# A quantized FFN on 32 tokens a core: four column strips, unpacking ahead, and a third of its weight units on GpSimd

### What is the reference?

```python
W[k,n] = scales[g_idx[k],n] * (code4[k,n] - (zero4[g_idx[k],n] + 1))   # 4-bit codes, groups of 128 rows
Wg, Wu = dequant(gate...), dequant(up...)          # 1024 x 2752 each
Wd = dequant(down...)                              # 2752 x 1024
x = x + (silu(ln(x) @ Wg) * (ln(x) @ Wu)) @ Wd
```

### Which lines change?

- The FFN computes the core's own 32 tokens only, with all columns of gate, up and down. The products take four column strips of 32 partitions, each with another quarter of the output columns: gate and up as pieces of 512 and 176 columns in each of four quarters of 688, down as four quarters of 256 columns. Units become 1024, 1024 and 704 columns for a row of codes; down has 24 units of 1024 columns where it had 12. `own` is the identity's columns for the own tokens; the turns, row sums and copies of x and h take 32 columns.
- From unit 12 on, every third unit up to unit 66 (19 of 72) is multiplied by GpSimd: ScalarE copies its codes to bfloat16 and its scales out of PSUM, both double buffered; GpSimd multiplies the two. These units expand into a bank pair of their own, one after another.
- The codes of gate and up are unpacked whole, in four instructions, before the first unit.
- Expansions go 3 for 4 items, at least 3 ahead; five down units are expanded before the gate and up stage ends.
- Seven bfloat16 products of 256 columns stand ahead of the swap in the last layer norm and thirteen behind it; nothing reads them.
- ScalarE runs Silu once on a scratch column after the copy of x, ahead of the first Silu that counts.
- The down codes' transfers read 1.4 MB in place of 0.7 and wait for the last scores of the fifth block, whose buffers they overwrite.

```diff
-IH = INTER // 2
-PIECES = [(0, 459), (459, 459), (918, 458)]
+IQ = INTER // 4
+PIECES = [(0, 512), (512, IQ - 512)]
+S3W = IQ + PIECES[1][1]
...
-OWN = D // 2
+SOWN = S // 2
...
+        scale_sb = [scale_c, cb6(D, F32)]
+        code_sb = [cb6(D), stage.bitcast(BF16)[:, 0:D]]
...
-        PAIR_ITEMS = [(e + 2 * b, m, q) for m in range(2) for e in range(2) for b in range(4) for q in range(3)]
...
+        UNIT_ITEMS = [(e + 2 * b, m, q) for m in range(2) for e in range(2) for b in range(4) for q in range(3)]
...
+        NP, NI = len(UNIT_ITEMS), len(UNIT_ITEMS) + ND
...
-        LEAD, EARLY = 2, 8
...
+        LEAD, EARLY = 3, 5
...
+        POOL_FIRST = 12
+        POOL_UNITS = [i for i in range(POOL_FIRST, NI - 3) if i % 3 == 0]
+        POOL_NO = {i: n for n, i in enumerate(POOL_UNITS)}
+        VEC_NO = {i: n for n, i in enumerate(i for i in range(NI) if i not in POOL_NO)}
...
         def expand_bank(i):
+            if i in POOL_NO:
+                return 2 if i < GATE_FREE else 4
+            return 6 if VEC_NO[i] % 2 == 0 else 0
...
+            sp.wait_ge(sc_done1, 4)
...
+            for n, i in enumerate(POOL_UNITS):
+                if i < NW:
+                    G.wait_ge(w_used, USE_NO[LAST + i // 2])
+                elif i - NW < NP:
+                    G.wait_ge(gu_used, i - NW + 1)
+                G.wait_ge(code_kept, n + 1)
+                G.wait_ge(scale_kept, n + 1)
+                rows = pool_rows(i)
+                G.tensor_tensor(w_slot(i)[0:rows], code_sb[n % 2][0:rows], scale_sb[n % 2][0:rows], ALU.mult
+                                ).then_inc(weight_pool, 1)
...
-                if i == GATE_LEFT:
-                    M.wait_ge(sil_done, 2)
-                before = bank_before(i)
-                if before is not None:
-                    M.wait_ge(weight_made, before + 1)
-                for h in range(2):
-                    if i < NP:
-                        j, m, q = PAIR_ITEMS[i]
-                        (q0, w), r = PIECES[q], slice(64 * (i % 2) + 32 * h, 64 * (i % 2) + 32 * h + 3 * GROUPS[0])
-                        rows, lhs, rhs = P, hot[r, (m * PACK + j) * P:(m * PACK + j + 1) * P], s3[r, m, q0:q0 + w]
-                    else:
-                        t, rows, _, _ = down_tile(2 * (i - NP) + h)
+                if i in POOL_NO:
+                    if POOL_NO[i] >= 1:
+                        M.wait_ge(scale_kept, POOL_NO[i])
+                    if i == GATE_FREE:
+                        M.wait_ge(sil_done, 2)
+                elif VEC_NO[i] >= 2:
+                    M.wait_ge(weight_vec, VEC_NO[i] - 1)
+                b = expand_bank(i)
+                if i < NP:
+                    j, m, q = UNIT_ITEMS[i]
+                    table = slice((m * PACK + j) * P, (m * PACK + j + 1) * P)
+                    for part in range(2 if q == 2 else 1):
+                        w = PIECES[q // 2][1]
+                        c0 = (PIECES[1][0] if q == 2 else 0) + part * w
+                        for h in range(2):
+                            r = slice(64 * (q % 2) + 32 * h, 64 * (q % 2) + 32 * h + 3 * GROUPS[0])
+                            ins = M.matmul(bank(b + h)[:, part * w:(part + 1) * w], hot[r, table], s3[r, m, c0:c0 + w],
+                                           start=True, stop=True, skip_group_check=True)
+                else:
+                    t, rows, _, _ = down_tile(i - NP)
+                    for h in range(2):
                         r = slice(64 * h, 64 * h + 3 * GROUPS[1])
-                        w, lhs, rhs = OWN, hotd[r, t * P:t * P + rows], s3d[r, :]
-                    ins = M.matmul(bank(expand_bank(i) + h)[0:rows, 0:w], lhs, rhs, start=True, stop=True,
-                                   skip_group_check=True)
+                        ins = M.matmul(bank(b + h)[0:rows, :], hotd[r, t * P:t * P + rows], s3d[r, :], start=True, stop=True,
+                                       skip_group_check=True)
                 ins.then_inc(scale_spread, 1)
+
+            def keep_warm(out, n):
+
+                for _ in range(n):
+                    M.matmul(out, identh[:], hot[:, 0:out.shape[1]], start=True, stop=True, skip_group_check=True)
 
...
+            keep_warm(bank(5)[:, 256:512], 7)
             ln_swap(5)
+            keep_warm(bank(WD_BANK)[:, 0:256], 13)
             M.wait_ge(ln_rows, 6)
             for j in range(PACK):
                 for h in range(2):
-                    ins = M.matmul(bank(2 + j // 4)[half(h), j % 4 * S:(j % 4 + 1) * S],
+                    ins = M.matmul(bank(4 + j // 4)[half(h), j % 4 * SOWN:(j % 4 + 1) * SOWN],
                                    ln[half(h), :].rearrange("p (r j) -> p j r", j=PACK)[:, j, :],
-                                   ident[half(h), half(h)], start=True, stop=True, skip_group_check=True)
+                                   own[half(h), tile(h)], start=True, stop=True, skip_group_check=True)
                 if j % 4 == 3:
                     ins.then_inc(xj_done, 1)
             for i in range(NW - 2, NW):
...
-                while expanded < min(NP + EARLY, max(NW + 7 * t // 8, t + LEAD)):
+                while expanded < min(NP + EARLY, max(NW + 2 + 3 * t // 4, t + LEAD)):
                     expand(expanded)
                     expanded += 1
-                M.wait_ge(weight_made, t + 1)
-                if t == NP // 2:
-                    M.wait_ge(weight_made, UP_FREE)
-                if t % 24 in (12, 15, 18):
-                    zero_products(t // 24, t % 24 // 3 - 4)
-                j, m, q = PAIR_ITEMS[t]
-                _, w = PIECES[q]
-                for jh in range(2):
-                    ins = M.matmul(gu_bank(m, q)[half(jh), 0:w], xT[:, j, :], w_slot(t)[:, jh, 0:w], start=(j == 0),
+                j, m, q = UNIT_ITEMS[t]
+                if q == 0:
+                    continue
+                if q == 1:
+                    made(M, t - 1)
+                made(M, t)
+                if t == 2:
+                    M.wait_ge(xs_ready, 2)
+                if t == NP // 2 + 1:
+                    M.wait_ge(scale_kept, pools_below(GATE_FREE))
+                if t % 24 in (13, 17):
+                    zero_products(m, q - 1)
+                for c in range(4):
+                    w = w_four(t)[:, c % 2, c // 2] if q == 2 else w_pair(t - 1 + c // 2)[:, c % 2]
+                    ins = M.matmul(gu_bank(m, q - 1)[tile(c), 0:w.shape[1]], xT[:, j, 0:SOWN], w, start=(j == 0),
                                    stop=(j == PACK - 1), skip_group_check=True)
-                ins.then_inc(gu_used, 1)
-            for i in range(expanded, NP + EARLY + 1):
+                ins.then_inc(gu_used, 3 - q)
...
+                while expanded < min(NI, NP + max(EARLY + 2 + 3 * u // 4, u + LEAD)):
                     expand(expanded)
                     expanded += 1
-                M.wait_ge(weight_made, NP + u // 2 + 1)
-                for ch in range(2):
-                    M.matmul(bank(DOWN_BANK)[half(ch), 0:256], hT[0:rows, n, half(jh)],
-                             w_slot(NP + u // 2)[0:rows, u % 2, ch * 256:(ch + 1) * 256], start=False, stop=False,
-                             skip_group_check=True)
+                made(M, NP + u)
+                for d in range(4):
+                    M.matmul(down_block[tile(d)], hT[0:rows, n, tile(c)],
+                             w_slot(NP + u)[0:rows, d * 256:(d + 1) * 256], start=False, stop=False, skip_group_check=True)
...
+            def keep_codes(i):
+                n = POOL_NO[i]
+                A.wait_ge(unpacked, unpackings(i))
+                if n >= 2:
+                    A.wait_ge(weight_pool, n - 1)
+                A.copy(code_sb[n % 2][0:pool_rows(i)].rearrange("p (b n) -> p b n", b=2), operands(i)[1]).then_inc(code_kept, 1)
+
+            def keep_scale(i):
+                n = POOL_NO[i]
+                A.wait_ge(scale_spread, i + 1)
+                A.copy(scale_sb[n % 2][0:pool_rows(i)].rearrange("p (b n) -> p b n", b=2), scale_of(i)).then_inc(scale_kept, 1)
+
+            for i in POOL_UNITS[0:2]:
+                keep_codes(i)
+                keep_scale(i)
+
+
             ln_root(5)
             A.wait_ge(xj_done, 1)
-            A.copy(xT[:, 0:4, :], bank(2)[:, 0:256].rearrange("p (j t) -> p j t", j=4)).then_inc(xj_act, 1)
-            for q, (q0, w) in enumerate(PIECES):
-                A.wait_ge(gu_used, NP // 2 - 2 + q)
-                A.activation(sil[:, q0:q0 + w], gu_bank(0, q)[:, 0:w], ACT.Silu).then_inc(sil_done, 1)
-            for b in (0, 2):
-                A.wait_ge(ht_done, b + 1)
-                A.copy(hT[:, 4 * b:4 * b + 4, :], bank(b).rearrange("p (n c) -> p n c", n=4)).then_inc(ht_act, 1)
+            A.copy(xT[:, 0:4, 0:SOWN], bank(4)[:, 0:P].rearrange("p (j t) -> p j t", j=4)).then_inc(xj_act, 1)
+            A.activation(mx_lat[:, 0:1], mx_lat[:, 0:1], ACT.Silu)
+
+            for i in POOL_UNITS[2:]:
+                if i == GATE_FREE:
```

(51 more changed lines are left out.)

187 lines of the change are left out of this document (105 added, 82 removed).

### What did one profiled run look like?

How to read it: one execution, slowest core, us unless ns; L and a number is a source line. 1 busy time by engine, 2 the same in 40 slices (tenths; PEclk the granted TensorE clock), 3 DMA queues, 4 the chain that set the end, 5 groups by cost and what they waited for, 6 DMA issues and landing times.

```text
span 492.3 us, 7023 instructions; the slowest of 8 cores (485.3 to 492.3 us)
## 1 busy us (share of the span) xinstructions
PE 445.6 (91%) x2935; PEld 215.8 (44%) x2957; DVE 262.3 (53%) x432; ACT 131.2 (27%) x258; POOL 59.4 (12%) x80
## 2 busy tenths in 40 slices
PE   2797999999999998999999969999967769989997
PEld 1473745737444335555555623333412133222263
DVE  2578264495440125655555351037744785888751
ACT  3474123313021144544444310243201010010000
POOL 0000000000018757862000000000000000000000
PEclk9899999999999999999999989999999978999999
DMA  7999999257199999995444578999999910000000
GB/s 198 338 337 294 345 341 347 98 179 250 45 314 293 310 326 337 343 352 184 171 172 172 184 263 261 317 350 342 345 345 347 350 50 1 2 0 0 1 1 11
DMA packets 17858, 109.75 MB, mean 223 GB/s; under 512 B 3459, under 2 KB 3875, under 8 KB 5387
## 3 DMA queue, kind: packets, MB, share of 16 engines
...
HBM read 109.17 MB, written 0.13 MB: 222 GB/s over the span
## 4 chain that ended last, share of the span: by engine, by line
PE 73%; DMA 12%; DVE 10%; ACT 2%; issue 1%; SPq 1%; DVEq 0%
PE ps L184 24%; DMA ring<-in_stream 12%; PE ps L981 8%; PE ps L311 8%; PE ps L314 7%; PE ps L810 6%; PE ps L800 3%; PE ps L734 3%; PE ps L923 3%; PE ps L1012 2%; DVE ring L1506 2%; DVE ring L1329 1%; DVE region_a L298 1%; PE ps L964 1%; PE ps L754 1%
## 5 line engine op out<-in xcount | busy, mean ns | idle before, releaser
L184 PE MATMUL ps<-ring,xT 128*64 128x512 f32 (+1 forms) x480 | 106.1, 589 | 1.1 <-ACT xT L241 1.1
L1506 DVE TENSOR_TENSOR ring<-region_a,ps 128x918 f32<-128x918 uint8 (+1 forms) x48 | 52.6, 1109 | 25.7 <-PE ps L923 23.6
L311 PE MATMUL ps<-region_a 128*128 128x256 bf16 x384 | 46.3, 278 | 14.7 <-DVE region_a L298 12.7
L184 PEld LDWEIGHTS ps<-ring,xT 128*64 128x64 f32 x480 | 33.4, 138 | 58.3 <-issue 53.2
L311 PEld LDWEIGHTS ps<-region_a 128*128 128x128 bf16 x384 | 37.8, 100 | 24.2 <-DVE region_a L298 13.2
L981 PE MATMUL ps<-ring,xT 128*64 128x459 f32 (+1 forms) x192 | 46.7, 581 | 0.0
L314 PE MATMUL ps<-region_a 128*128 128x512 bf16 x184 | 45.6, 394 | 0.9 <-issue 0.7
L184 PE MATMUL ps<-ring,region_b 128*64 128x512 f32 x128 | 30.8, 604 | 9.8 <-DMA ring<-in_stream 9.8
L1149 ACT CAST region_a<-ps 128x512 bf16<-128x512 f32 (+1 forms) x48 | 21.4, 483 | 45.5 <-PE ps L800 45.5
L184 PE MATMUL ps<-ring,region_a 128*64 128x512 f32 x128 | 30.8, 604 | 0.0
L810 PEld LDWEIGHTS ps<-region_b,region_a 128*128 128x128 bf16 (+1 forms) x432 | 24.1, 97 | 14.8 <-issue 9.7
...
...
## 6 DMA issues: line engine op xcount, KB each, us to landing
...
```

Of the source, the lines that this page charges most:

```text
L184: ins = M.matmul(out[half(h), 0:n], lhs(c * kts + k), w[:, k, h * n:(h + 1) * n], start=(first and k == 0), stop=(last and k == kts - 1), ...
L311: ins = M.matmul(out[:, hh * 256:(hh + 1) * 256], wkv[w][:, k, head * P:(head + 1) * P], ctxT[a_][:, c % 2, k, :], start=(f and hh == 0), ...
L1506: V.tensor_tensor(w_slot(i)[0:rows, :, 0:w], code, ps[0:rows, expand_bank(i):expand_bank(i) + 2, 0:w], ALU.mult).then_inc(weight_made, 1)
```

### What were the times without the change?

| | us |
|---|---|
| median of 2 runs | 495.52 (493.6 to 497.43) |
| the profiled execution, its time | 494.1 |
| its span, slowest core (core 0) | 492.3 |
| spans of all cores | 485.3 to 492.3 |

### What was expected?

TensorE was taken to bound gate and up, the weight stream the time until 397.06 us. Norm and turns -4.2, gate and up -26.2 and tail +9.3 gave 473 us, 4.4% faster; range 464 to 488.

### What happened to the run time?

Faster: a run takes 2.8% less time than it did.

| | before | changed |
|---|---|---|
| median | 496.03 us (10 runs) | 480.99 us (11 runs) |
| ratio of the times | | 0.9715, 95% interval 0.9688 to 0.9742 |
| profiled execution | 494.1 us, span 492.3 (core 0) | 479.93 us, span 478.1 (core 7) |

What follows compares the result with a forecast made beforehand.

Steps and rivals of the forecast that it cites:

- What bounds: Gate and up stage: TensorE stays the bound, over 90% busy, with the other engines keeping up.
- Price of four strips: Gate and up: four strips as cheap as two, 1.01 us for 512 columns, 0.43 for 176; stage 36.4 instead of 62.6.
- The rival that four strips are two: Gate and up, tail: four strips' passes run two after two, stage 57.4, 500 us in all; chance 0.06.
- GpSimd's and ScalarE's prices: Unit making: 2.14 us for GpSimd's 1024-column product, 1.04 and 1.02 for ScalarE's copies of codes and scales.
- a GpSimd unit of 3.2 us: Rival on unit making: GpSimd's unit takes 3.2 us in place of 2.14, 481 us in all; chance 0.16.
- Unpacking ahead at no cost: Before VectorE's first unit: four gate and up unpackings, 1.6 us each, fall into its idle 12.41 us.
- The norm: Last layer norm: table load right behind ScalarE's copies, root slightly earlier than before, 0.2 us of gain.
- Turns and sums, 3.3 us: Between norm and gate and up: 3.3 us instead of 7.3, by halved columns and fillers holding the clock at 2.4 GHz.
- The tail, 28.0 us: Last gate and up product to the last zero products: 28.0 us, 9.3 more than before, the largest loss.
- The walk: Tail step by step from the last gate and up product: row sums done at 4.8 us, unit 60 at 16.3, end 28.0.
- the walk's 24.8 us without waits: Tail: its end if VectorE were never kept waiting, with 13 units and four unpacks from 6.1 us on.
- the two engines share a port: Rival on GpSimd and VectorE: each GpSimd unit of 2.14 us stops VectorE, 494 us in all; chance 0.05.

Runs made afterwards that it cites:

- e2: Changed kernel with no units by GpSimd and no ScalarE copies of codes and scales, all 72 units by VectorE; 1% slower than the kernel before.
- e5: Changed kernel with ScalarE's root of the last layer norm moved ahead of unit 15's scale copy; norm 3.52 us, ratio 0.966 to the kernel before.
- e12: Changed kernel with the turns loading 64 neighbouring columns instead of every eighth, output not the reference's; turns 1.12 us instead of 2.11 to 2.13.
- e6: Changed kernel plus 12 and 10 filler products in the tail before the products of units 60 and 66; tail 30.68 us, 1.07 less.
- e4: Changed kernel with the six unpackings of the down codes moved ahead into gate and up; ratio 0.9624 to the kernel before.
- e7: Changed kernel with down codes unpacked ahead in gate and up, and tail expansions four units ahead instead of three; tail 24.94 us, ratio 0.9555.

### Why was the prediction right in its direction and short in its size?

- **What bounds.** Right. TensorE is busy 35.75 of 36.71 us in the new stage.
- **Price of four strips.** Right: 1.00 and 0.44 us against 1.01 and 0.43; the stage has 36.30 us as a mean of the cores, 36.4 were forecast. The loss that the Trainium skill's TensorE: Matmul & The Clock Gate (Measured speedup vs the span model) gives for three strips doesn't show with these four: 1.00 us is no more than two strips take by the working.
- **The rival that four strips are two.** Refuted by the same row.
- **GpSimd's and ScalarE's prices** from the lines through smaller shapes: right, 2.15 against 2.14, 1.05 and 1.01 against 1.04 and 1.02. TensorE doesn't wait for GpSimd in gate and up, only 0.96 us for ScalarE's copies. Without the two engines the stage takes 54.87 (e2), half clock included. That the median, 481 us, is the one forecast for a GpSimd unit of 3.2 us is coincidence: the unit takes 2.15.
- **Unpacking ahead at no cost.** Right: four instructions of 1.59 us from 364.69 to 371, ahead of VectorE's first unit at 377.11.
- **The norm.** The position of the table load was right; the sign of the step was not. 0.2 us of gain were forecast (3.94 against 4.14), and as a mean of the cores the norm went from 3.90 to 4.17. Four cores of the kernel before have 3.5, as e5 has with the load out of the way: the load's place costs 0.65 us. And beside GpSimd's product VectorE's normalising takes 0.74 us instead of 0.55.
- **Turns and sums, 3.3 us.** Wrong: 4.44 as a mean, 4.17 where the clock was held. Halved columns were taken for halved time, and the pace of the turns was set by the weight loads' reading: 4.17 against 3.18 in e12, 1 us. The rest is the clock, which the fillers held on three of eight cores.
- **The tail, 28.0 us: the term of the sum that was mis-sized.** It measured 31.8. The walk's order was right, its waits stand where it put them (unit 60 ready 17.4 us behind the last gate and up product against 16.3, unit 66 25.4 against 22.5). Missing were the unpackings' stretch by GpSimd (the four behind the last gate and up product take 0.68 + 1.23 + 1.98 + 1.74 = 5.6 us, the walk had 2.8) and the clock behind TensorE's waits, 1.07 us (e6): 3.9 together, where 3.8 were missing. The clock's part is shown by e6. That unpackings lie on the path is shown by e4 at full clock (30.68 to 27.04); but e4 takes them out whole, so that the stretch costs just 2.8 there is argued, not shown. The walk's 4.8 us to the first down product were met (4.79) by luck: the row sums took 1.5 us and not 2.2, and the step ahead of them 3.3 and not 2.6, for a fifth unpacking, at 441.20, that GpSimd stretched. Nor is e7's 24.94 the walk's 24.8 us without waits: that sum holds four unpackings, 2.8 us, which e7 has made before the tail, so some 3 us of waits are left in e7. I had weighed that the two engines share a port against a row with one operand in PSUM and dropped it for all; it held for unit products and not for the unpacking, a tensor_scalar from SBUF to SBUF.
- **What stays open.** Why the fillers hold the clock on one core and not on another of the same program, and why the wait of 1.92 us is followed by half clock on seven cores and not on the eighth; and the 1.1 us of the stream's end, which no run separates from its spread.
